# Third radial layer placed in the middle of a half unit's sums

**Profile.** How to read it: one execution, slowest core, us unless ns; L and a number is a source line. 1 busy time by engine, 2 the same in 40 slices (tenths; PEclk the granted TensorE clock), 3 DMA queues, 4 the chain that set the end, 5 groups by cost and what they waited for, 6 DMA issues and landing times. The chain is left out here.

```text
span 4213.8 us, 88515 instructions
## 1 busy us (share of the span) xinstructions
PE 3736.1 (89%) x23398; PEld 2830.1 (67%) x23398; DVE 2881.2 (68%) x7520; ACT 2030.8 (48%) x6662; POOL 2868.4 (68%) x3000
## 2 busy tenths in 40 slices
PE   3999998989999999987999999999999999999974
PEld 2676777767676767676666666666666666666654
DVE  6646555554646464645888888888888888888866
ACT  4434333343434343426555555555555555555532
POOL 5676776767676666652777777777777777777712
PEclk9999999999999999999999999999999999999987
DMA  6555555555555454556444445454544454444423
GB/s 206 158 139 155 142 149 145 145 151 140 159 135 160 130 157 135 154 151 233 132 134 132 134 132 134 131 134 132 134 132 134 131 134 132 133 132 132 134 79 116
DMA packets 633403, 596.45 MB, mean 142 GB/s; under 512 B 414102, under 2 KB 485927, under 8 KB 632376
## 3 DMA queue, kind: packets, MB, share of 16 engines
q0 software_dynamic: 142384, 386.86, 32.9%
q1 hardware_dynamic: 453156, 146.30, 14.2%
q10 hardware_dynamic: 37576, 59.98, 4.1%
HBM read 500.61 MB, written 92.25 MB: 141 GB/s over the span
## 5 line engine op out<-in xcount | busy, mean ns | idle before, releaser
L1188 POOL DMA_INDIRECT work<-up_tab,work x1616 | 1539.8, 953 | 497.1 <-issue 450.0
L628 POOL DMA_INDIRECT acc<-h_tab,edge_sb x1328 | 1255.4, 945 | 575.0 <-issue 480.4
L1471 ACT ACTIVATE work<-work 128x64 f32<-128x64 f32 x4848 | 1201.3, 334 | 835.9 <-DMA work<-up_tab,work 835.9
L1499 PE MATMUL ps<-mlp,work 128*128 128x128 f32 x3232 | 763.7, 318 | 151.1 <-DVE work L1544 139.7
L1499 PEld LDWEIGHTS ps<-mlp,work 128*128 128x128 f32 x3232 | 492.4, 192 | 479.7 <-issue 292.5
L1486 PE MATMUL ps<-m_diag,work 128*128 128x512 f32 x1616 | 803.1, 620 | 10.3 <-DMA work<-r_tab 10.3
L819 PEld LDWEIGHTS ps<-work,acc 128*128 128x128 f32 x5312 | 640.4, 193 | 113.3 <-issue 98.0
L819 PE MATMUL ps<-work,acc 128*128 128x128 f32 x5312 | 649.8, 276 | 10.4 <-DVE work L950 10.4
L1502 PE MATMUL ps<-mlp,work 128*128 128x32 f32 x3232 | 628.6, 277 | 0.0
L660 ACT ACTIVATE edge_sb<-edge_sb 128x128 bf16<-128x128 bf16 x867 | 284.6, 391 | 513.4 <-DVE edge_sb L972 491.6
L1501 PE MATMUL ps<-mlp,work 128*128 128x32 f32 x3232 | 497.4, 236 | 0.0
(11 more groups left out here) (241 smaller groups left out, 4055.9 us busy)
## 6 DMA issues: line engine op xcount, KB each, us to landing
r_tab<-acc ACTq DMA_DIRECT2D x202, 256.0 KB
work<-r_tab SPq DMA_DIRECT2D x202, 256.0 KB
work<-up_tab,work POOLq DMA_INDIRECT x1616
acc<-h_tab,edge_sb POOLq DMA_INDIRECT x1328
mlp<-in_edge_attr SPq DMA_DIRECT2D x198, 64.0 KB
h_tab<-work SPq DMA_DIRECT2D x10, 640.0 KB, 6.7
work<-x_tab SPq DMA_DIRECT2D x1, 6400.0 KB, 21.4
x_tab<-mlp ACTq DMA_DIRECT2D x50, 125.0 KB
```

Source lines behind the costliest of these rows:

```text
L628: pool.indirect_dma_start(out=rows_1[:, s, q, :], out_offset=None, in_=h_tab, in_offset=bass.IndirectOffsetOnAxis(ap=idx_1[:, i % 3, q:q + ...
L1188: pool.indirect_dma_start(out=rows_g[:, s, q, :], out_offset=None, in_=table, in_offset=bass.IndirectOffsetOnAxis(ap=idx[:, s, q:q + 1], a ...
L1471: last = nc.scalar.activation(x1s[:, j, v, g, :], rows_g[:, s, q, (v + 1) * C:(v + 2) * C], ACT.Copy, scale=sh[:, s, a:a + 1])
L1499: nc.tensor.matmul(bank[:, 0:4 * W], pair[:, 2, :], hot[:, 1:5, :].rearrange("p a w -> p (a w)"), start=(g == 0), stop=False)
```

**Timings so far.**

- time, median of 3 runs: 4214.34 us (4211.13 to 4217.43)
- time of the profiled execution: 4215.61 us
- its span: 4213.8 us
- PE busy: 3736.1 us (89%)
- DVE busy: 2881.2 us (68%)
- POOL busy: 2868.4 us (68%)
- ACT busy: 2030.8 us (48%)
- mean granted TensorE clock: 0.982

**Task.**

```python
# first layer
support = h @ W_neighbor
gathered = support[src] * edge_weight[:, None]
x = x + h @ W_self + segment_sum(gathered, dst) + bias
# radial network of the second layer, per edge (16 -> 64 -> 64 -> 64)
r = silu(edge_rbf @ M1)
r = silu(r @ M2)
r = silu(r @ M3)
```

**Patch.**

`sums` gets a range of its four columns. It waits for rows and one-hots only if it begins with column 0, and signals its end only if it ends with the last. In the loop of nine rounds each half's sums are called in two parts of two columns, four products each, and `step_b` stands between the two parts and no longer ahead of both. The four last units behind the loop call `sums` and `step_b` as before.

```diff
-                def sums(use, k9, i, j):
+                def sums(use, k9, i, j, part=(0, G)):
 
                     s = i % 2
-                    pe.wait_ge(got1[s][j], k9 * (16 * G) + 16 * G)
-                    if j == 0:
-                        pe.wait_ge(hot1[s], use + 1)
-                        pe.wait_ge(added1[s], use)
-                    for g in range(G):
+                    if part[0] == 0:
+                        pe.wait_ge(got1[s][j], k9 * (16 * G) + 16 * G)
+                        if j == 0:
+                            pe.wait_ge(hot1[s], use + 1)
+                            pe.wait_ge(added1[s], use)
+                    for g in range(*part):
                         q = j * G + g
                         for half in range(2):
                             mm = nc.tensor.matmul(sums_ps[s][:, half * WU:(half + 1) * WU], rows_1[:, s, q, half * P:(half + 1) * P],
                                                   hot_u[:, s, q, :], start=(q == 0 and half == 0), stop=(q == 7 and half == 1))
-                    mm.then_inc(summed1[s][j], 1)
+                    if part[1] == G:
+                        mm.then_inc(summed1[s][j], 1)
...
                                     chunk(k, c)
                                     c += 1
+                                sums(use, k9, i, j, (0, G // 2))
                                 if j < STEPS[i]:
                                     step_b(k, m)
-                                sums(use, k9, i, j)
+                                sums(use, k9, i, j, (G // 2, G))
                                 if j < STEPS[i]:
                                     step_c(k, m)
```

**Estimate beforehand.** The prediction took TensorE's wait before the third product as the time to win and GpSimd's gathers as the next bound: 127 us less 22 us gives a gain of 105 us, so 4109 us, range 4085 to 4155.

**After the run.** Each kernel is compared with runs of the kernel before on the same chip; the chips differ by up to 0.25% (4212.74, 4220.79 and 4223.47 us for the kernel before), so ratios are the safer numbers.

The account below looks back on a forecast made before the run.

Parts of the forecast that it names:

- The idle time before the third product disappears: First graph layer's loop: four products of the sums fill TensorE's wait before L789, 115.7 us in 181 waits; L789 starts 0.2 us later.
- The sum: 127 us to be had: Nine rounds of TensorE's loop: 115.7 / 181 x 198 steps = 127 us of idle time, 14.1 us of each 194.7 us round.
- The gathers are the next bound and take back 20 to 25 us: GpSimd: 144 gathers need 180 us a round, TensorE alone 180.6 us; the two lose 2 to 3 us a round to each other.
- 105 us in all: Whole kernel: 127 us of idle time less 22 us lost to the gathers gives 105 us gained, so 4109 us.
- The SiLU after the third product ends in time for the next step: Behind L789: the SiLU has the other 0.98 us of sums, a transpose and mostly a chunk, so the next step should not wait.
- The way to a slower kernel: First half of the sums waits for rows before L789: about 46 us over 198 steps, 4260 us; chance of slower 0.03.

**Why the prediction was right, and which of its terms were off.**

The forecast was 4109 us, within 4085 to 4155; the kernel took 4095.32 us. The main cause of the gain of 117.4 us: TensorE no longer waits, once in each of 198 steps, for ScalarE's SiLU ahead of the third radial product. Products of the sums, which were due anyway, fill that time, until the gathers on GpSimd become the bound. A round of the loop went from 195.65 to 182.09 us, and 144 gathers at one in 1.25 us need 180 us.

- *The idle time before the third product disappears.* Right: 115.7 us of waits fell to 1.5 us in the same stretch of time. The third product was to start about 0.2 us later for it; it starts 1.77 us behind the second one in both kernels, so not even that was lost. With only one of four columns put ahead, 0.31 us of each wait stayed and the gain was 71.3 us.
- *The sum: 127 us to be had, from 0.75 us and less of idle time in each of 198 steps.* This term was too small. With a quarter of the gathers left out of both kernels, so that they bind neither, the change is worth 165.3 us. I had added up the idle times of the trace, 0.75 us in a step. The starts show the true size: the third product started 1.77 us after the second one, where an unhindered product starts 0.86 us after it, so a wait cost 0.91 us, and a step went from 6.16 to 5.28 us. Six of the 22 steps of a round have a chunk's products behind the second product and last for two half units. Such a step went from 9.80 us (878.32 - 868.52) to 9.22 us (827.58 - 818.36, in the changed kernel with three gathers of four), where 0.31 us was marked. Over a round, 16 x 0.88 + 6 x 0.58 = 17.6 us, against the 14.1 us of the prediction. With the gathers out of the way the rounds give 196.2 - 177.6 = 18.6 us as means, and 194.8 - 177.1 = 17.7 us where all of them ran at a granted clock of 1.00. The lines of the step with a chunk, before and then after:

```profile
870.38 0.60 PE L828 MATMUL ps<-edge_sb 128*128 128x343 bf16 x3
871.29 1.12 PE L789 MATMUL ps<-mlp,m_sb 128*128 128x512 f32 x2 [0.31 <-ACT mlp L668]
878.32 1.05 PE L778 MATMUL ps<-acc,m_sb 128*128 128x128 f32 x8
```

```profile
818.36 1.16 PE L778 MATMUL ps<-acc,m_sb 128*128 128x128 f32 x8
820.22 0.60 PE L830 MATMUL ps<-edge_sb 128*128 128x343 bf16 x3
820.65 1.05 PE L820 MATMUL ps<-work,acc 128*128 128x128 f32 x8
827.58 1.05 PE L778 MATMUL ps<-acc,m_sb 128*128 128x128 f32 x8
```

In "TensorE: Matmul & The Clock Gate", section "Step-by-step: what each phase is for", the Trainium skill says that the drain of one product overlaps the fill of the next. The second product's record of 1.02 us, whose successor starts after 0.86 us, fits that; no run here shows how much of the 0.16 us is that overlap and how much is the computed end of the record.

- *The gathers are the next bound and take back 20 to 25 us.* The mechanism was right, the size too small: the rounds are 182.09 us with all gathers and 177.6 us with three of four, 4.5 us each or 40 us in nine, and by the ratios of the whole time (0.972 and 0.9607) it is 48 us. The 2 to 3 us a round of the forecast came from no row. TensorE's own round is not 180.6 us, level with the gathers' 180, but 177.6 us, below it. So 2.4 of the 4.5 us are the gathers' own time beyond TensorE's, which the first miss hid: GpSimd sets the pace. The other 2.1 us, by difference, are what the two lose to each other and what a slightly lower granted clock costs (0.98 to 1.00 in these rounds); the two were not told apart. With 158 us of products taken out of the changed kernel, the ratio to the kernel before went from 0.972 only to 0.968, and the round to 180.8 us. The kernel before was no slower or faster with fewer gathers (ratio 1.0005).
- *105 us in all.* It came close because the two misses pull against each other: 165 minus 48, instead of 127 minus 22. In part that is luck, as neither term was right. In part it is the bound: with the gathers at 180 us a round, what the first term lacked could not come out in the time.
- *The SiLU after the third product ends in time for the next step.* Right: no wait for it shows after the change. With the whole half unit's sums put ahead of the third product such a wait does come, 28.6 us of it, and the step is 0.19 us longer; yet that kernel's ratio is 0.9695 (0.9677 to 0.9713), no worse than the change's 0.972 (0.9707 to 0.9733). So the middle is not what matters here. A step that is 0.19 us longer costs nothing that shows while the gathers set the round. A further reason is possible, that sums which end earlier release the rows earlier; that was not isolated.
- *The way to a slower kernel, first halves that wait for rows ahead of the third product.* It did not happen with the changed kernel. Only with TensorE's work cut did waits for gathered rows appear, 33.8 us.

The new wait of the changed kernel, 25.9 us for ScalarE at chunks, depends on the gathers' pace too: it was 0.9 us with three gathers of four and 82.8 us with less TensorE work. The exact path is not settled. VectorE waits 36.0 us for the loads of edge weights, but to issue these loads ahead of the next source indices changed nothing (ratio 0.9704).

**What to carry to other kernels.**

If an engine in program order waits for another one's result at a fixed place of each step, move work that is ready into that place; about as much as the wait is long did here, and half of that brought 71.3 of 117.4 us. Take the size of such a wait on TensorE from start to start against the same pair of products where nothing waits, not from the idle time alone. Then compute each other engine's own time for the same round: here GpSimd's 180 us cut a gain of 165 us to about 120, and the next step for this kernel is fewer or cheaper gathers, not a better order on TensorE: with a quarter of them left out another 48 us went.

**What the runs showed of the hardware.**

- A TensorE product that had to wait cost 0.16 us more than its marked idle time: 1.77 us from start to start against 0.86 us, with 0.75 us marked idle; with a chunk's product in between, 0.31 us marked idle and 0.47 us lost (start to start 0.91 us against 0.44 us). With 0.29 us marked before a first product behind a chunk, 0.34 us was lost (0.89 us against 0.55 us).
- GpSimd's gathers of 128 rows take 0.95 us and a gap of 0.30 us each where nothing holds them up, back to back for tens of microseconds, before and after the change; with TensorE's work cut, 1328 of them took 1731.8 - 61.0 = 1670.8 us, 1.26 us each.
- TensorE's granted clock moved within a run: six rounds of the kernel before took 194.7 to 195.1 us at 1.00, the last two 198.1 and 197.8 us at 0.98.
